# The second layer's block turned and scaled by an fp32 product with a diagonal, and rounded in ScalarE's copy out of PSUM

### What does this kernel compute?

```python
def act_quant_fake(x):
    scale = 127.0 / jnp.clip(jnp.max(jnp.abs(x), axis=-1, keepdims=True), EPS, None)
    return jnp.clip(jnp.round(x * scale), -128.0, 127.0) / scale
...
h = layernorm(x, ln1_w, ln1_b)      # rows of 128
h = bitlinear(h, w1, b1)            # 128 -> 512
h = jax.nn.gelu(h, approximate=False)
h = layernorm(h, ln2_w, ln2_b)      # rows of 512
out = bitlinear(h, w2, b2)          # 512 -> 128, w2 rounded to -1, 0, 1 times a scale
```

### Which lines change?

`ln2` stays fp32 and goes to TensorE as the stationary operand; the moving operand is a diagonal of the rows' scales (`diag2`, the identity times `to_int`, made by ScalarE), so the product is the block turned and scaled. ScalarE adds 1536 as it copies the product out of PSUM to fp16, which rounds it. The 1536 stays in `q2_t`; a product of ones with `w2_off` (minus 1536/128 times the column sums of `w2_q`), made once before the stage, takes its share off in the second layer's PSUM. The PSUM bank holds one fp32 block of 512 columns where it held two of fp16, so the second block's product waits for the first one's copy. The first block's product now stands at step (0, 2), the second at (1, 0). VectorE may write `ln2` again only once TensorE has read it.

```diff
@@ -951,19 +958,23 @@
                   .then_inc(rT_done, 1)
 
             def turn_q2(m, p):
+                pe.wait_ge(diag_ready, 2 * m + p + 1)
+                if p == 1 or valid(m - 1, 0, PAIRS):
+                    pe.wait_ge(q2_t_ready, 2 * m + p)
                 for c in range(4):
-                    lo = (4 * p + c) * P // 2
-                    mm = pe.transpose(q2t_ps[:, lo:lo + P // 2].bitcast(F16), q2[:, p, c * P:(c + 1) * P],
-                                      ident_h[:, :])
+                    mm = pe.matmul(q2t_ps[:, c * P:(c + 1) * P], ln2[:, p, c * P:(c + 1) * P], diag2[:, p, :],
+                                   start=(c == 0), stop=(c == 3), skip_group_check=True)
                 mm.then_inc(q2T_done, 1)
 
             def up(i):
                 pe.matmul(m1_ps[i][:, :], q1_t[:, i, :], w1_q[:, :], start=True, stop=True).then_inc(m1_done, 1)
 
             def down(i):
+                pe.matmul(m2_ps[:, i * P:(i + 1) * P], ones_h[:, :], w2_off[:, :], start=True, stop=False,
+                          skip_group_check=True)
                 for c in range(4):
                     mm = pe.matmul(m2_ps[:, i * P:(i + 1) * P], q2_t[:, i, c * P:(c + 1) * P],
-                                   w2_q[:, c * P:(c + 1) * P], start=(c == 0), stop=(c == 3), skip_group_check=True)
+                                   w2_q[:, c * P:(c + 1) * P], start=False, stop=(c == 3), skip_group_check=True)
                 mm.then_inc(m2_done, 1)
 
             def layer1(m):
@@ -989,6 +1000,8 @@
                         if at == (0, 1) and valid(m - 5, 0, PAIRS):
                             if valid(m - 6, 0, PAIRS):
                                 pe.wait_ge(o_ready, 2 * m - 10)
+                            else:
+                                pe.wait_ge(w2_off_ready, 1)
                             pe.wait_ge(q2_t_ready, 2 * m - 8)
                             down(0)
                             down(1)
@@ -1001,12 +1014,10 @@
                                 mm = pe.transpose(in_ps[:, q1t_at + i * P // 2:q1t_at + (i + 1) * P // 2].bitcast(F16),
                                                   q1[:, i, :], ident_h[:, :])
                             mm.then_inc(q1T_done, 1)
+                        if at == (0, 2) and valid(m - 4, 0, PAIRS):
+                            turn_q2(m - 4, 0)
                         if at == (1, 0) and valid(m - 4, 0, PAIRS):
-                            for i in range(2):
-                                pe.wait_ge(q2_ready, 2 * m - 7 + i)
-                                if i == 0 and valid(m - 5, 0, PAIRS):
-                                    pe.wait_ge(q2_t_ready, 2 * m - 8)
-                                turn_q2(m - 4, i)
+                            turn_q2(m - 4, 1)
                         if at == (1, 1) and valid(m - 2, 0, PAIRS):
                             pe.wait_ge(q1_t_ready, m - 1)
                             if valid(m - 3, 0, PAIRS):
@@ -1024,6 +1035,11 @@
                             pe.wait_ge(x1_t_ready, m + 2)
                             rnn_x(0)
 
+
+            pe.wait_ge(ones_ready, 1)
+            for c in range(4):
+                mm = pe.matmul(m2_ps[:, 0:D], ones_h[:, :], w2_q[:, c * P:(c + 1) * P], start=(c == 0), stop=(c == 3))
+            mm.then_inc(colsum_done, 1)
             turn_x1(0)
             pe.wait_ge(x1_t_ready, 1)
             rnn_x(0)
@@ -1136,10 +1152,15 @@
                 act.activation(x1_t[:, :, :], in_ps[:, x1t_at:x1t_at + 2 * P].rearrange("q (a n) -> q a n", a=2),
                                ACT.Identity, bias=b2_off[:, :]).then_inc(x1_t_ready, 1)
 
+            def diagonals(m):
+                act.wait_ge(to_int_ready, m + 3)
+                for p in range(2):
+                    act.activation(diag2[:, p, :], ident[:, :], ACT.Copy, scale=to_int[:, 2 + p:3 + p]).then_inc(diag_ready, 1)
+
+
             def copy_q2(m, p):
-                act.wait_ge(q2T_done, 2 * m + 2)
-                act.activation(q2_t[:, p, :], q2t_ps[:, p * HID // 2:(p + 1) * HID // 2].bitcast(F16),
-                               ACT.Copy, bias=-MAGIC_H).then_inc(q2_t_ready, 1)
+                act.wait_ge(q2T_done, 2 * m + p + 1)
+                act.activation(q2_t[:, p, :], q2t_ps[:, 0:HID], ACT.Copy, bias=MAGIC_H).then_inc(q2_t_ready, 1)
 
             def round1(m, p):
 
@@ -1148,14 +1169,6 @@
                     act.wait_ge(q1T_done, m)
                 act.activation(q1[:, p, :], ln1[:, p, :], ACT.Copy, bias=MAGIC_H,
                                scale=to_int[:, p:p + 1]).then_inc(q1_ready, 1)
-
-            def round2(m, p):
-
-                act.wait_ge(to_int_ready, m + 3)
-                if p == 0 and valid(m - 1, 0, PAIRS):
-                    act.wait_ge(q2T_done, 2 * m)
-                act.activation(q2[:, p, :], ln2[:, p, :], ACT.Copy, bias=MAGIC_H,
-                               scale=to_int[:, 2 + p:3 + p]).then_inc(q2_ready, 1)
 
             def gelu(m, p):
                 act.wait_ge(hid_ready, 2 * m + p + 1)
@@ -1203,20 +1216,20 @@
                             square2(m - 3, s)
                         if at in ((0, 0), (0, 1)) and valid(m - 1, 0, PAIRS):
                             square1(m - 1, s)
+                        if at == (0, 1) and valid(m - 4, 0, PAIRS):
+                            diagonals(m - 4)
                         if at == (0, 2) and valid(m - 2, 0, PAIRS):
                             round1(m - 2, 0)
                             round1(m - 2, 1)
-                        if at == (0, 2) and valid(m - 4, 0, PAIRS):
-                            round2(m - 4, 0)
                         if at == (0, 3) and valid(m - 4, 0, PAIRS):
-                            round2(m - 4, 1)
+                            copy_q2(m - 4, 0)
                         if at == (1, 0) and valid(m - 2, 0, PAIRS):
                             act.wait_ge(q1T_done, m - 1)
                             act.activation(q1_t[:, :, :],
                                            in_ps[:, q1t_at:q1t_at + P].bitcast(F16).rearrange("q (a n) -> q a n", a=2),
                                            ACT.Copy, bias=-MAGIC_H).then_inc(q1_t_ready, 1)
-                        if at in ((1, 0), (1, 1)) and valid(m - 4, 0, PAIRS):
-                            copy_q2(m - 4, s)
+                        if at == (1, 1) and valid(m - 4, 0, PAIRS):
+                            copy_q2(m - 4, 1)
                         if at == (1, 2) and valid(m + 1, 0, PAIRS):
                             copy_x1(m + 1)
                         if at in ((1, 2), (1, 3)) and valid(m - 2, 0, PAIRS):
@@ -1480,6 +1493,7 @@
                 dve.tensor_scalar(wq_out[:, :], wq_tmp[:, 1, :], MAGIC, None, ALU.subtract).then_inc(wq_ready, 1)
 
             def turn_weights():
+                dve.memset(ones_h[:, :], 1.0).then_inc(ones_ready, 1)
                 dve.tensor_scalar(turn_w[:, 0, :], ident[:, :], 1.0 / D, None, ALU.subtract).then_inc(turn_ready, 1)
                 dve.wait_ge(turn_ready, 1)
                 dve.tensor_tensor(turn_w[:, 1, :], turn_w[:, 0, :], ln1w_sb[:, :], ALU.mult).then_inc(turn_ready, 1)
@@ -1530,6 +1544,9 @@
             dve.wait_ge(res_ready, QUADS)
             dve.tensor_scalar(b2_off[:, :], b2_col[:, :], -1.0, None, ALU.mult).then_inc(b2_ready, 1)
 
+            dve.wait_ge(colsum_done, 1)
+            dve.tensor_scalar(w2_off[:, :], m2_ps[:, 0:D], -MAGIC_H / P, None, ALU.mult).then_inc(w2_off_ready, 1)
+
             def row(j):
                 return res[:, ds(j, 1), :].rearrange("q a n -> q (a n)")
 
@@ -1627,9 +1644,9 @@
                     if has_3:
                         after(n)
                         dve.wait_ge(n2_read, m - 2)
-                        if valid(m - 4, 0, PAIRS):
-                            dve.wait_ge(q2_ready, 2 * m - 6)
                         for p in range(2):
+                            if valid(m - 4, 0, PAIRS):
+                                dve.wait_ge(q2T_done, 2 * m - 7 + p)
                             n = sig(dve.scalar_tensor_tensor(ln2[:, p, :], n2[:, p, :], rsq[:, 2 + p:3 + p],
                                                              ln2b_sb[:, :], ALU.mult, ALU.add))
                     hidden(0)
```

More of the change, by code:

```diff
@@ L130, in build @@
         w1_q = sb("w1_q", [P, HID], BF16)
-        w2_q = sb("w2_q", [P, HID], BF16)
+        w2_q = sb("w2_q", [P, HID], F16)
         w_abs = sb("w_abs", [P, 2])
@@ L263, in build @@
         q1_t = sb("q1_t", [P, 2, P], BF16)
-        q2 = sb("q2", [P, 2, HID], F16)
-        q2_t = sb("q2_t", [P, 2, HID], BF16)
+        diag2 = sb("diag2", [P, 2, P])
+        q2_t = sb("q2_t", [P, 2, HID], F16)
+        ones_h = sb("ones_h", [P, P], F16)
+        w2_off = sb("w2_off", [P, D], F16)
         o_sb = [sb(f"o_sb{p}", [P, D]) for p in range(2)]
@@ L369, in build @@
         gel_ready = sem("gel_ready")
-        q2_ready = sem("q2_ready")
+        diag_ready = sem("diag_ready")
+        ones_ready = sem("ones_ready")
```

(2 more changed lines are left out.)

### What did one profiled run look like?

The page is one execution under the profiler, slowest core; times in us unless marked ns, Lnnn a source line. Parts: engine busy times, 40 slices in busy tenths (PEclk is TensorE's granted clock), DMA queues, the critical chain, the costliest instruction groups (busy, mean ns, idle before and its releaser), DMA issues.

```text
span 695.4 us, 19982 instructions
## 1 busy us (share of the span) xinstructions
PE 589.3 (85%) x5413; PEld 460.5 (66%) x5418; DVE 489.3 (70%) x2332; ACT 309.7 (45%) x1201; POOL 257.8 (37%) x579
## 2 busy tenths in 40 slices
PE   1799999999999999995899999999747888888853
PEld 1676666666666666664789898988736666676632
DVE  3678888888888888887655555555312789998886
ACT  0333333333333333332334343434212688888874
POOL 3035554444555544455000000000056666664221
PEclk9989999999999999996899999999955577868755
DMA  5911110001111001113122221212111111211001
GB/s 151 393 34 32 32 32 28 22 31 32 32 32 33 28 21 31 33 32 115 54 77 70 69 74 62 75 60 75 39 54 53 42 44 60 60 57 49 24 16 30
DMA packets 33908, 39.75 MB, mean 57 GB/s; under 512 B 6706, under 2 KB 30410, under 8 KB 33494
## 3 DMA queue, kind: packets, MB, share of 16 engines
q1 hardware_dynamic: 28912, 30.21, 13.5%
q0 software_dynamic: 4096, 8.40, 4.0%
q10 hardware_dynamic: 870, 0.79, 0.4%
HBM read 23.62 MB, written 13.63 MB: 54 GB/s over the span
## 4 chain that ended last, share of the span: by engine, by line
PE 54%; DVE 18%; issue 10%; ACT 6%; POOL 6%; DMA 2%; SPq 1%; DVEq 1%; ACTq 1%; POOLq 0%
PE bank L692 28%; PE bank L914 12%; POOL we_sb L625 4%; PE bank L704 3%; PE bank L680 2%; DVE s_act L1349 2%; ACT g_c L1054 2%; PE bank L983 2%; DVE g_e_p L1303 2%; DVE g_rh_p L1286 2%; DVE xt_sb L1633 2%; PE bank L885 1%; POOL rsq L649 1%; DVE xt_sb L1572 1%; DMA we_sb<-slots_out,slot 1%
## 5 line engine op out<-in xcount | busy, mean ns | idle before, releaser
L625 POOL DMA_INDIRECT we_sb<-slots_out,slot x64 | 66.3, 1036 | 202.5 <-DMA slots_out<-e_y 178.4
L692 PE MATMUL bank<-bias,ones_b 128*128 128x256 bf16 (+1 forms) x434 | 104.6, 249 | 0.0
L1506 DVE SCALAR_TENSOR_TENSOR e_act<-bank,be_col,e_gl 128x256 f32<-128x256 f32 x129 | 54.5, 477 | 54.2 <-ACT e_gl L1119 50.0
L914 PE MATMUL bank<-xg_t,we_sb 128*128 128x256 f16 x774 | 92.5, 274 | 0.0
L914 PEld LDWEIGHTS bank<-xg_t,we_sb 128*128 x774 | 76.2, 98 | 8.9
L606 POOL DMA_INDIRECT slots_in<-h_tok,sent x64 | 74.0, 1156 | 17.5 <-issue 17.0
L983 PEld LDWEIGHTS bank<-r_t,rwh_sb 128*128 128x128 f32 x254 | 58.5, 272 | 31.2 <-ACT r_t L1199 26.5
L983 PE MATMUL bank<-r_t,rwh_sb 128*128 128x32 f32 x254 | 61.9, 333 | 14.1 <-ACT r_t L1199 13.3
L1054 ACT ACTIVATE g_c<-bank 128x32 f32<-128x32 f32 x128 | 25.2, 197 | 101.1 <-PE bank L692 101.1
L572 POOL TENSOR_SCALAR hot_q<-iota_e,tix 128x12 f32<-128x12 f32 x62 | 20.1, 329 | 127.7 <-DVE tix L1342 127.7
L692 PEld LDWEIGHTS bank<-g_rh_p,w_prod 128*128 128x128 f16 x384 | 27.7, 98 | 58.9 <-DVE g_rh_p L1286 24.4
(11 more groups left out here) (225 smaller groups left out, 1438.1 us busy)
## 6 DMA issues: line engine op xcount, KB each, us to landing
xg<-slots_in SPq DMA_DIRECT2D x43, 128.0 KB, 2.0
slots_out<-e_y SPq DMA_DIRECT2D x43, 128.0 KB, 1.9
e_gl<-in_we SPq DMA_DIRECT2D x32, 144.0 KB, 2.2
we_sb<-in_we SPq DMA_DIRECT2D x1, 2304.0 KB
res<-in_x_tok SPq DMA_DIRECT2D x1, 2048.0 KB, 12.6
res<-x SPq DMA_DIRECT2D x16, 128.0 KB, 2.0
out<-o_sb SPq DMA_DIRECT2D x32, 64.0 KB, 1.7
xt_sb<-in_x_t SPq DMA_DIRECT2D x1, 1792.0 KB, 7.9
```

What stands on the lines that cost most here:

```text
L625: pool.indirect_dma_start(out=y_got[:, k, 2 * m + p, :], out_offset=None, in_=slots_out, in_offset=bass.IndirectOffsetOnAxis(ap=slot[:, k, ...
L692: return pe.matmul(dst, w, v, start=False, stop=False, skip_group_check=True)
L914: mm = pe.matmul(ps[:, n * T_ROWS:(n + 1) * T_ROWS], we1_p[:, ds(e * (2 * HR) + (at + w_part * W_LO), P)], xg_t[p][:, x_part, :], start=(n ...
L1506: dve.scalar_tensor_tensor(e_act[p][:, c, :], up_ps[p][n][:, at:at + T_ROWS], be1_col[:, c, ds(i, 1)], e_gl[p][:, c * T_ROWS:(c + 1) * T_R ...
```

### What were the times without the change?

| | |
|---|---|
| median of 3 | 699.23 us (698.27 to 699.36) |
| the profiled execution | 697.19 us, span 695.4 us |
| busy over the span | PE 589.3 us, DVE 489.3 us, ACT 309.7 us, POOL 257.8 us |
| last stage | about 540 us to 695 us of the span |
| 630 to 648 us | PE busy 13.73, DVE 16.70, ACT 15.46, POOL 6.70 of 18.00 us; granted clock 0.91 |
| 611 to 630 us | PE busy 18.20, DVE 16.92, ACT 15.70, POOL 12.04 of 19.00 us; granted clock 0.55 |

### What did the forecast say?

The prediction took the kernel to be bound by a loop through several engines, not by one. It added 16 x 1.1 = 17 us for the repetitions and about 1 us for set-up, predicting 716 us, range 705 to 727.

### Faster or slower?

Change in run time: +2.8%.

| | before | changed |
|---|---|---|
| median, 5 runs each | 698.34 us (698.27 to 699.36) | 718.61 us (715.57 to 720.18) |
| the profiled execution | 697.19 us, span 695.4 us | 715.57 us, span 713.8 us |
| busy over the span | PE 589.3, DVE 489.3, ACT 309.7, POOL 257.8 us | PE 606.0, DVE 490.8, ACT 302.3, POOL 260.2 us |

The changed kernel takes 1.0276 times as long, 95% interval 1.025 to 1.0301: 20.3 us slower. The execution that was profiled is the fastest of the changed kernel's five and faster than the five of the kernel before, so the traces have to account for 18.4 us between the spans. TensorE is busy 16.7 us longer, ScalarE 7.4 us less, VectorE practically the same. Lines have moved: VectorE's second normalisation is L1650 (it was L1633), its copy of the first layer's product L1589 (L1572), its centring L1598 (L1581), TensorE's products are L965 (the transposes were L956).

The account below looks back on a forecast made before the run.

Parts of the forecast that it names:

- a series that VectorE and the rest of the loop must wait for: Last stage, after ScalarE's squares: diagonal 0.4, product 1.2, recurrence step and tanh 0.7, copy 0.6, second product 1.2 us.
- the price of the fp32 products: TensorE gains 8 fp32 products a repetition: 0.25 us each, 2.0 us at the high clock, near 4 at the low.
- ScalarE's saving: ScalarE drops two roundings of 0.72 us each and gains two diagonals: 0.75 us a repetition saved, not at the loop's end.
- The two diagonals: New work on ScalarE, making the scale diagonals for TensorE: about 0.7 us a repetition for both.
- The rival forecast: ScalarE's earlier release advances the recurrence and TensorE gets the high clock: half a microsecond a repetition won, 692 us; faster 0.08.
- VectorE's overwriting of the block: Second half of VectorE's second normalisation must wait for the second product: begins about 643.8 us, against 643.0 before.
- that second wait: VectorE's copy of the first layer's product, behind the overwriting, slips from 643.63 to 644.7 us, by about 1.1 us.
- 4.1 us until the second product ends: Sum of the new series from the end of ScalarE's squares at 639.7 us, ending at about 643.8 us.
- 0.9 us for a recurrence step and a matmul behind it: TensorE, after the second product: a recurrence step and the first layer's product, estimated at 0.9 us.
- the recurrence step and tanh between the first product and its copy: Within the new series, the recurrence step behind the first product and its tanh were to take 0.7 us.
- the high-clock loss: Whole loop slips about 1.1 us a repetition; over 16 repetitions, with a little ScalarE saving given back, 17 us.
- the set-up: Work for the change besides the 16 repetitions: about 1 us.

### Why was the forecast right?

The forecast was 716 us, 705 to 727, and 718.6 us were measured. The cause it gave was the right one in kind: TensorE's fp32 products lengthen a series that VectorE and the rest of the loop must wait for. That the number came so close is partly luck, as errors in it go opposite ways. Point by point:

- Main cause, as measured: the four passes of the fp32 product. When the same kernel, with all its waits and its order, multiplied only the upper halves of the words in one bf16 pass, it took 700.0 us: 18.8 of the 20.3 us were gone. When the kernel before got about that much TensorE time and nothing else of the change (each transpose issued four times, 46.0 us in the stage where the fp32 products take 46.8), it took 716.6 us, 18.0 us more. The Trainium skill, "FP8 and Floating Point Precision", section "TensorE Precision Notes", counts four passes through the array for a true fp32 product. The trace agrees: at the high clock four fp32 products took 1.13 us, 0.28 each with the fill, against 0.061 us for one fp16 transpose of the same 128 columns, 0.24 for four.
- The forecast put the price of the fp32 products at 0.25 us each at the high clock, taken from other fp32 matmuls of the same width, and about twice that at the low one. The trace has 1.13 to 1.16 us for four at the high clock, 0.28 to 0.29 each, and 2.02 us at the low one. That step held, a little low.
- It put ScalarE's saving at 0.75 us a repetition, off the end of the loop. The two diagonals took 0.69 us where 0.7 had been estimated. ScalarE was busy 7.4 us less over the span, where 16 x 0.75 is 12, and none of it showed in the time: with the passes gone the kernel was still 1.5 us slower than before, not faster. The rival forecast was 692 us, by an earlier recurrence and a higher clock. The clock did rise (below), but the recurrence was held up: ScalarE's tanh waited 26.4 us for the recurrence's matmul in the stage, against 6.4 us before.
- It named VectorE's overwriting of the block as what counts. This was too narrow: with three buffers, so that VectorE never waited there, the kernel still took 712.1 us. The 18.3 us wait at that instruction fell away and 10.8 us of waiting for the first layer's product took its place. The forecast had named that second wait behind the first, as one series; in fact they are two ways on which the same TensorE time arrives. Closing the first left the second, and the fourfold transposes, where VectorE had no such wait ahead of its overwriting, cost 18.0 us.
- The terms that were mis-sized: at the high clock the forecast had VectorE's copy of the first layer's product begin 5.0 us after ScalarE's squares, which is 1.1 us late: 4.1 us until the second product ends, and 0.9 us for a recurrence step and a matmul behind it. In the changed kernel's repetition at the high clock the second product ended 651.10 - 647.34 = 3.76 us after the squares, mainly because the recurrence step and tanh between the first product and its copy held the copy up by 0.29 us (648.94 to 649.23) and not by 0.7. The copy began 0.71 us after that, once VectorE's own overwriting of the second half had run; TensorE's share would have been shorter still, 0.36 us in the kernel with three buffers (the second product ended at 647.62, the first layer's matmul at 647.98). So the copy began 651.81 - 647.34 = 4.47 us after the squares, against 643.63 - 639.69 = 3.94 us before: 0.53 us late, half of what was forecast, and that repetition lost 0.44 us (9.51 against 9.07).
- What made up for it: the forecast counted 16 repetitions at the high-clock loss, with up to 1.8 us at the low clock only as an upper end. Of the first ten in the changed kernel, five had a product in the low clock and lasted 10.2 to 11.3 us; four of the others lasted 9.5 us, and one 10.52 us, in which VectorE first waited 1.25 us for GpSimd's root. Against the same ten of the kernel before, low clock and all, they lost 0.90 us each. The next four lost 1.45 us each: the kernel before got down to 7.51 us a repetition as the earlier layers ran out of pairs, and the changed one not below 9.17, as VectorE now waited for both products of a pair (1.43 and 1.06 us in the last of the four). The mean over the 14, 10.11 - 9.06 = 1.05 us, is close to the 1.1 us of the forecast only because the forecast was too high for the first ten and too low for the last four.
- It had 1 us for the set-up ahead of the stage, where the trace has the stage begin 0.8 us earlier. For the last two repetitions its 1.1 us each make 2.2 us, where they and the drain behind them took 4.4 us more: there VectorE waits for both products of a pair, 1.22 and 1.98 us, and 3.7 us for the very last product, 1.7 before. Its terms, 17 and 1 us on 699.2 us, also add up to 717 us and not 716.

### What carries over to other kernels?

A wait that appears with a change, even one as long as the whole loss, shows where the loss surfaces and not what it is made of: remove the wait and shrink the work behind it in separate kernels, since here the first gave back 6.7 us by the medians and the second 18.8. Moving a transpose and a scaling onto TensorE as an fp32 product bought ScalarE 7.4 us with 30.6 us of TensorE (46.8 against 16.2); where a recurrence runs through TensorE's queue, such time can stand in front of its next step. Cost a matmul at both clocks when the profile shows both, and sum repetition by repetition, the last ones by themselves, where other work no longer hides a wait.

### What did the runs show of the hardware?

The granted clock was higher where TensorE had more to do. From 553 us to the end it was 0.70 in the kernel before and 0.85 in the changed one, 0.83 in the kernel whose transposes were issued four times and 0.68 in the one with one-pass products:

```profile
553.00:712.00 159.00, 121.87 (x1028) 100.19 (x1027) 121.94 (x303) 111.64 (x383) 67.87 (x81) 0.83 0.13 38
```

```profile
553.00:698.00 145.00, 110.30 (x677) 88.05 (x676) 122.28 (x303) 105.25 (x383) 68.28 (x81) 0.68 0.14 41
```

(the kernel with fourfold transposes, then the one with one-pass products; length of the window, busy time and instructions of PE, PEld, DVE, ACT, POOL, granted clock, DMA share, GB/s). So the kernels with more TensorE work ran it at a higher clock and still ended later. The kernel before seems to lose some time to the low clock itself: its repetitions last 8.98 and 9.07 us at a granted clock of 1.00, and two that follow one another at 0.53 and 0.57 last 8.86 and 10.03 us, 9.45 in the mean. No run changed the clock alone. The Trainium skill, "TensorE: Matmul & The Clock Gate", section "HAM oscillation — how this bites in real kernels", describes a loop whose matmuls stop again and again to wait for DMA, and whose clock falls each time. That the clock goes up and down here from one repetition to the next is alike; here TensorE waited for ScalarE and VectorE and in no case for a DMA. What begins or ends a low stretch in this kernel was not tried.

In the changed kernel the clock kept a rhythm with the loop for a while: repetitions of 11.04, 10.22 and 9.51 us at 0.81, 0.91 and 0.95 granted were followed by 11.03, 10.21 and 9.51 us at the same three clocks. The first of each three had the first block's product at 1.2 GHz, 2.02 us where 1.16 us is the price at 2.4 GHz, and the second had a part of it there (1.70 us in the later one).
